# Value convolution of a window attention: from diagonal matmuls and VectorE taps to packed matmuls over four shifted copies

**Profiler page.** One profiled execution on the slowest core, in us unless ns is written; L12 is line 12 of the kernel. 1 busy time (PEld: TensorE's weight loads), 2 busy tenths in 40 slices (PEclk: granted clock), 3 DMA queues, 4 the chain that ended last, 5 costly groups with the idle time before them and its releaser, 6 DMA issues. The chain is left out here.

```text
span 10360.9 us, 196491 instructions
## 1 busy us (share of the span) xinstructions
PE 8035.1 (78%) x50752; PEld 4914.9 (47%) x50752; DVE 6953.0 (67%) x15735; ACT 4840.9 (47%) x11167; POOL 4806.1 (46%) x6816
## 2 busy tenths in 40 slices
PE   6888889898888988875666777777677777766783
PEld 3444444444444444433455555555555555554331
DVE  4666666666666666654677777777777777774664
ACT  4666676666666666662223233322333233322445
POOL 1222222222222222224777777777777777772000
PEclk8999999999999999996788888888888888877886
DMA  0000000000000000005777777777777777773105
GB/s 17 14 15 15 8 15 15 15 15 8 15 15 15 15 15 15 2 17 177 235 240 242 240 240 245 241 234 242 242 240 239 240 238 243 238 217 111 68 0 198
DMA packets 373935, 1256.89 MB, mean 121 GB/s; under 512 B 69400, under 2 KB 70936, under 8 KB 358424
## 3 DMA queue, kind: packets, MB, share of 16 engines
q0 software_dynamic: 284672, 950.76, 31.4%
q1 hardware_dynamic: 85640, 267.50, 6.8%
q10 hardware_dynamic: 2448, 25.69, 0.7%
HBM read 1057.55 MB, written 186.12 MB: 120 GB/s over the span
## 5 line engine op out<-in xcount | busy, mean ns | idle before, releaser
L286 POOL DMA_INDIRECT sa_got<-scratch_table,sa_idx x3456 | 3481.2, 1007 | 1158.5 <-issue 978.1
L957 POOL COPY at_kvsel<-at_kv 128x128 f32 x3136 | 1159.7, 370 | 2430.7 <-PE at_bank L1043 1245.1
L361 DVE SCALAR_TENSOR_TENSOR sa_got<-sa_got,sa_frac 128x256 f32<-128x256 f32 x3456 | 1468.5, 479 | 881.4 <-DMA sa_got<-scratch_table,sa_idx 807.9
L533 PE MATMUL sa_p_turn<-sa_ident,sa_smp 128*128 128x128 f32 x3536 | 724.7, 323 | 1068.3 <-DVE sa_smp L367 1021.2
L689 ACT ACTIVATE sa_samp<-sa_p_turn 128x384 f32<-128x384 f32 (+1 forms) x1200 | 578.6, 486 | 2004.7 <-PE sa_p_turn L533 2003.0
L1319 DVE SCALAR_TENSOR_TENSOR at_oimg<-at_vpad,at_taps,at_oimg (+1 forms) x1584 | 1107.6, 699 | 156.6 <-DVE at_oimg L1307 67.6
L533 PEld LDWEIGHTS sa_p_turn<-sa_ident,sa_smp 128*128 128x128 f32 x3536 | 478.9, 165 | 1288.9 <-issue 1270.1
L367 DVE SCALAR_TENSOR_TENSOR sa_smp<-sa_got,sa_frac 128x128 f32<-128x128 f32 x3456 | 1012.4, 348 | 40.9
L541 PE MATMUL sa_p_conv<-sa_samp,sa_wdcn 128*128 128x256 f32 x3744 | 971.3, 411 | 9.5 <-ACT sa_img L697 9.5
L1074 PE MATMUL at_bank<-at_vpad,at_diag 128*128 (+1 forms) x2016 | 876.1, 549 | 2.3 <-DVE at_vpad L1267 2.3
L1487 ACT ACTIVATE at_prob<-at_scores,at_nmax 128x256 f32<-128x256 f32 x1568 | 725.5, 470 | 269.6 <-DVE at_nmax L1291 268.3
(11 more groups left out here) (228 smaller groups left out, 14477.2 us busy)
## 6 DMA issues: line engine op xcount, KB each, us to landing
scratch_table<-sa_trow SPq DMA_DIRECT2D x416, 256.0 KB, 5.0
sa_got<-scratch_table,sa_idx POOLq DMA_INDIRECT x3456
at_padded<-in_x_pad SPq DMA_DIRECT2D x16, 1682.0 KB, 7.1
scratch_after<-at_z SPq DMA_DIRECT2D x16, 1568.0 KB, 5.6
sa_shared<-scratch_after SPq DMA_DIRECT2D x16, 1568.0 KB, 10.0
sa_xin<-scratch_after SPq DMA_DIRECT2D x64, 392.0 KB, 6.0
scratch_after<-sa_img ACTq DMA_DIRECT2D x16, 1568.0 KB, 7.8
qu_xin<-scratch_after SPq DMA_DIRECT2D x16, 1568.0 KB, 6.5
```

The costliest lines, as they stand in the source:

```text
L286: pool.indirect_dma_start(out=got[rows, slot, k, :], out_offset=None, in_=tables[j][:, :], in_offset=bass.IndirectOffsetOnAxis(ap=cells[ro ...
L361: last = dve.scalar_tensor_tensor(out=got[rows, slot, k, 0:2 * C], in0=got[rows, slot, k, 2 * C:4 * C], scalar=parts(tap)[:, 0:1], in1=got ...
L533: last = pe.transpose(p_turn[(j + t + g) % 2][:, k * TP:k * TP + m], smp[0:m, g, k, :], ident[0:m, 0:m])
L957: copy = pool.tensor_copy(kvsel[:, buf(odd, v), :, k, :], kv[:, bass.ds(src, 1), :, :].rearrange("c o t p -> c (o t) p"))
```

**Timings so far.**

- Time, median of 3 runs: 10367.54 us (10364.58 to 10372.51)
- The profiled execution: 10362.51 us, span 10360.9 us
- Busy share of the span: PE 78%, DVE 67%, ACT 47%, POOL 46%
- Attention (first 18 of 40 slices), PE busy tenths: 8 to 9
- Load of an input image (at_padded): 1682.0 KB, 7.1 us from issue to landing
- Store of an output image (scratch_after from at_z): 1568.0 KB, 5.6 us

**Task.**

```python
B, C, H, W = (16, 128, 56, 56)
QK, HEADS, NWIN, TOPK, MLPR = (128, 4, 7, 4, 3)
...
x = x + _dwconv(x, pos_w, pos_b)                     # 3x3, one filter per channel
y = _ln(xh, ln1_g, ln1_b)
qkv = y @ qkv_w + qkv_b
...
logits = jnp.einsum('bpc,bqc->bpq', q_win * SCALE, k_win)
_, idx = jax.lax.top_k(logits, TOPK)                 # 4 of 49 windows for each of 49
kv_sel = jax.vmap(lambda t, i: t[i])(kv_pix, idx)
...
att = jax.nn.softmax(jnp.einsum('bpqhd,bpkhd->bphqk', q_pix * SCALE, k_sel), axis=-1)
o = jnp.einsum('bphqk,bpkhd->bpqhd', att, v_sel).reshape(B, P2, W2, C)
lepe = _dwconv(v_img, lepe_w, lepe_b)                # 5x5, one filter per channel, of the values
o = (o + lepe) @ wo_w + wo_b
xh = xh + o
z = _ln(xh, ln2_g, ln2_b)
xh = xh + (gelu(z @ mlp_w1 + mlp_b1) @ mlp_w2 + mlp_b2)
```

**Patch.**

- The value image is stored to DRAM and read back, row by row, as four copies shifted by one pixel, with channels grouped so that 32 channels x 4 shifts fill the 128 partitions. One matmul with a 128 x 32 weight then sums four horizontal taps for 32 channels, and four of them, on four column groups of TensorE, cover all channels. Five such rounds a row do 20 taps; VectorE does the other five (the fifth column).
- The softmax division goes from ScalarE to VectorE.
- GpSimd reads its four window numbers first, then does the four copies.
- The buffers `diag5` and `x2` go, to make room: the second residual is kept in `x1`, and GpSimd's copy of the next image into `x1` waits for the end of the MLP (`fin`) and not for the second norm (`z`).

```diff
-DVE_TAPS = 16
-LAST_TAPS = 10
+SHIFTS = 4
+DVE_TAPS = 5
+WP = W + 4
+V4 = 12 * WP
+V4_USED = 11 * WP + W
...
+        v_img = nc.dram_tensor("scratch_values", [C, (H + 4) * WP], F32).ap()
...
-        diag5 = sb("diag5", [C, 25, C])
+        packed = sb("packed", [C, SHIFTS, 5, 32])
+        v4 = sb("v4", [C, 2, SHIFTS, V4])
...
-        x2 = sb("x2", [C, HW])
...
         def std2(c):
-            return x1[:, ck(c)]
+            return oimg[:, ck(c)]
...
+            def store_values(b, first=False):
+                sp.wait_ge(S["vpad"], at(NCK * (b + 1)))
...
+                sp.dma_start(v_img[:], vpad[:].rearrange("c h w -> c (h w)")).then_inc(S["vstored"], 16)
+
+            def load_values(b, r, first=False):
+                if r == 0:
+                    sp.wait_ge(S["vstored"], 16 * b + 16)
...
+                if not first:
+                    sp.wait_ge(S["v4"], 64 * (NCK * b + r))
...
+                sp.wait_ge(S["lepe"], at(NCK * b + max(0, r - 1)))
...
+                for k in range(SHIFTS):
+                    sp.dma_start(v4[32 * k:32 * k + 32, r % 2, :, 0:V4_USED],
+                                 v_img.rearrange("(g c) n -> c g n", g=SHIFTS)[:, :, r * WIN * WP + k:r * WIN * WP + k + V4_USED]).then_inc(S["v4"], 16)
+
             def serve(b, more):
+                for r in range(1, NWIN):
+                    load_values(b, r)
                 if more:
                     sp.wait_ge(S["x1"], at(NCK * (b + 2)))
                     load(b + 2)
                 choice(b + 1)
+                store_values(b + 1)
+                load_values(b + 1, 0)
                 store(b)
...
+                        src = [pool.value_load(chosen[0:1, bass.ds(r * (NWIN * TOPK) + (v * TOPK + k), 1)], min_val=0, max_val=NW - 1) for k in range(TOPK)]
                         for k in range(TOPK):
-                            src = pool.value_load(chosen[0:1, bass.ds(r * (NWIN * TOPK) + (v * TOPK + k), 1)], min_val=0, max_val=NW - 1)
-                            copy = pool.tensor_copy(kvsel[:, buf(odd, v), :, k, :], kv[:, bass.ds(src, 1), :, :].rearrange("c o t p -> c (o t) p"))
+                            copy = pool.tensor_copy(kvsel[:, buf(odd, v), :, k, :], kv[:, bass.ds(src[k], 1), :, :].rearrange("c o t p -> c (o t) p"))
...
                 for c in range(NCK):
-                    pool.wait_ge(S["z"], at(NCK * b + c + 1))
+                    pool.wait_ge(S["fin"], at(NCK * b + c + 1))
                     pool.wait_ge(S["x1"], at(NCK * (b + 1) + c + 1))
...
+            def lepe(b, r, odd, rounds):
+
+                for k in rounds:
+                    if k == 0:
+                        pe.wait_ge(S["v4"], 64 * (NCK * b + r) + 64)
                         pe.wait_ge(S["tapped"], at(DVE_TAPS * (NCK * b + r - 1) + 1))
...
+                    for g in range(SHIFTS):
+                        last = pe.matmul(bank[7][32 * g:32 * g + 32, 0:CPX], packed[:, g, k, :],
+                                         v4[:, odd, g, :].rearrange("c (h w) -> c h w", w=WP)[:, k:k + WIN, 0:W], start=(k == 0), stop=(k == 4))
+                    if k == 4:
+                        last.then_inc(S["lepe"], 1)
...
-                        if last and 1 <= v < NWIN - 1:
-                            taps = DVE_TAPS - LAST_TAPS
-                            lepe_last(b, range(LAST_TAPS + taps * (v - 1) // (NWIN - 2), LAST_TAPS + taps * v // (NWIN - 2)))
-                        if not last and v >= 1:
-                            taps = 25 - DVE_TAPS
-                            lepe(b, r + 1, range(DVE_TAPS + taps * (v - 1) // (NWIN - 1), DVE_TAPS + taps * v // (NWIN - 1)))
+                        if not last and v >= 2:
+                            lepe(b, r + 1, 1 - odd, [v - 2])
...
-            def invert(n, i):
+            def normalise(n, i):
                 dve.wait_ge(S["exp"], at(n + 1))
-                dve.wait_ge(S["pn"], at(n - 1))
                 dve.reciprocal(inv[:, i, :], tot[:, i, :]).then_inc(S["rec"], 1)
+                dve.wait_ge(S["rec"], at(n + 1))
+                for g in range(2):
+                    last = dve.tensor_scalar(prob[:, i, g, :], prob[:, i, g, :], inv[:, i, g:g + 1], None, ALU.mult)
+                last.then_inc(S["pn"], 1)
...
-                        tap(b, r, done, v)
-                        invert(n, buf(odd, v))
-                        for k in range(done + 1, end):
+                        for k in range(done, end):
                             tap(b, r, k, v)
+                        normalise(n, buf(odd, v))
...
-                        normalise(n, buf(odd, v))
```

More of the change, by code:

```diff
@@ L863, in attention_phase @@
         names = ("const zero log log2 posed tapped diag load conv x1 moved mean dev sq var std rn y kv kcopy vcopy vpad ysum qkm qkmc logit lcopy "
-                 "top topidx issue sel issue_pe q qc qrow s vt vtc nb exp rec pn pt ptc pv oc lepe lepe2 qb wo x2 mean2 dev2 sq2 var2 std2 rn2 z "
+                 "top topidx issue sel issue_pe q qc qrow s vt vtc nb exp rec pn pt ptc pv oc lepe v4 vstored qb wo x2 mean2 dev2 sq2 var2 std2 rn2 z "
                  "m1 gelu m2 fin stored chosen").split()
@@ L899, in _ @@
             for dst, src in ((ident, w["ident"]), (mean_of, w["mean_of"]), (vec, w["vec0"]), (taps3, w["taps3"]), (taps5, w["taps5"]),
+                             (packed, w["taps5_packed"]),
                              (wqkv, w["wqkv"]), (wo, w["wo"]), (w1, w["w1"]), (w2, w["w2"])):
@@ L906, in choice @@
                 sp.wait_ge(S["topidx"], at(b + 1))
+                sp.sem_inc(S["issue"], 1)
                 sp.wait_ge(S["sel"], at(NW * b))
+                sp.sem_inc(S["issue"], 1)
                 sp.dma_start(chosen[:].rearrange("o (w k) -> o w k", k=TOPK), top_at[:, 0:TOPK]).then_inc(S["chosen"], 16)
@@ L911, in store @@
                 sp.wait_ge(S["fin"], at(NCK * (b + 1)))
+                sp.sem_inc(S["issue"], 1)
                 sp.dma_start(out_img[bass.ds(b, 1)].rearrange("o c n -> (o c) n"), z[:]).then_inc(S["stored"], 16)
+            def store_values(b, first=False):
+                sp.wait_ge(S["vpad"], at(NCK * (b + 1)))
+                sp.sem_inc(S["issue"], 1)
+                if not first:
+                    sp.wait_ge(S["v4"], 64 * NCK * b)
+                    sp.sem_inc(S["issue"], 1)
+                sp.dma_start(v_img[:], vpad[:].rearrange("c h w -> c (h w)")).then_inc(S["vstored"], 16)
+            def load_values(b, r, first=False):
+                if r == 0:
+                    sp.wait_ge(S["vstored"], 16 * b + 16)
+                    sp.sem_inc(S["issue"], 1)
+                if not first:
+                    sp.wait_ge(S["v4"], 64 * (NCK * b + r))
+                    sp.sem_inc(S["issue"], 1)
+                sp.wait_ge(S["lepe"], at(NCK * b + max(0, r - 1)))
+                sp.sem_inc(S["issue"], 1)
+                for k in range(SHIFTS):
+                    sp.dma_start(v4[32 * k:32 * k + 32, r % 2, :, 0:V4_USED],
+                                 v_img.rearrange("(g c) n -> c g n", g=SHIFTS)[:, :, r * WIN * WP + k:r * WIN * WP + k + V4_USED]).then_inc(S["v4"], 16)
             def serve(b, more):
+                for r in range(1, NWIN):
+                    load_values(b, r)
                 if more:
                     sp.wait_ge(S["x1"], at(NCK * (b + 2)))
+                    sp.sem_inc(S["issue"], 1)
                     load(b + 2)
                 choice(b + 1)
+                store_values(b + 1)
+                load_values(b + 1, 0)
                 store(b)
@@ L924, in _ @@
             choice(0)
+            store_values(0, first=True)
+            load_values(0, 0, first=True)
             if B > 2:
@@ L928, in _ @@
             serve(B - 2, False)
+            for r in range(1, NWIN):
+                load_values(B - 1, r)
             store(B - 1)
@@ L972, in _ @@
         def _(pe):
-            for n in ("conv mean var kv qkm logit q s vt pt pv lepe lepe2 wo mean2 var2 m1 m2".split()):
+            for n in ("conv mean var kv qkm logit q s vt pt pv lepe wo mean2 var2 m1 m2".split()):
                 pe.sem_inc(S[n], START)
-            pe.wait_ge(S["diag"], 34)
-            pe.wait_ge(S["const"], 144)
+            pe.wait_ge(S["diag"], 9)
+            pe.wait_ge(S["const"], 160)
             def conv(b, c, taps):
@@ L1066, in weigh_values @@
                 last.then_inc(S["pv"], 1)
-            def lepe(b, r, taps, first=False):
-                for k in taps:
-                    if k == DVE_TAPS and not first:
+            def lepe(b, r, odd, rounds):
+                for k in rounds:
+                    if k == 0:
+                        pe.wait_ge(S["v4"], 64 * (NCK * b + r) + 64)
                         pe.wait_ge(S["tapped"], at(DVE_TAPS * (NCK * b + r - 1) + 1))
[L1074 to L1088, removed]
+                        pe.sem_inc(S["issue_pe"], 1)
+                    for g in range(SHIFTS):
[3 more added lines that the diff above has]
```

(41 more changed lines are left out.)

**Forecast.** The attention's window loop was taken as bound by TensorE's work in windows with convolution taps and by the scores-to-scores loop in light ones. Terms -160 - 40 + 60 + 15 + 15 = -110 us gave 10,255 us, range 10,130 to 10,390.

**Effect.** Run time stayed within half a per cent, up by 0.29%.

The changed kernel takes 10389.61 us (median of 18 runs, 10380.19 to 10401.92) against 10361.34 us (18 runs, 10349.58 to 10377.15): ratio 1.0029, 95% interval 1.0023 to 1.0035. It is slower by about 28 us, where 110 us less was forecast. The time lies just inside the range, on the wrong side of the kernel before.

What follows compares the result with a forecast made beforehand.

Steps and rivals of the forecast that it cites:

- this wait: GpSimd's copy into x1 waits for the MLP's end, delaying the next selection: some 4 us an image, 60 us slower.
- what the windows win: Attention window loop: 3.68 us a window against 3.93, some 12 us an image, 10 counted, 160 us for 16 images.
- the 2.9 us: GpSimd's selection at an image's start: 0.37 us a copy plus 0.36 us a number, four times.
- The value copies' wait: Row 1 of an image may wait 1 us an image for its value copies: 15 us slower.
- The window loop: Attention: two windows a row near 4.0 us, five at 3.55 us, so a row becomes about 25.8 us.
- A round: TensorE's value convolution: eight instructions, 0.9 to 1.1 us, five rounds a row replacing nine taps of 0.87 us each.
- The division on VectorE: Softmax in each window: two divisions, about 0.3 us each, fitting before the transposes.
- the shortest windows: Light windows, bound by the loop from scores to the next scores: not shortened from 3.49 us.
- The first row's taps: Taps of an image's first row, in the tail: from 7.6 to about 5 us, 40 us less.
- The first scores of all: First image's start: waits for the store and read of the values, about 15 us slower.

**Why the prediction was wrong.**

**The main cause** of the slower kernel is GpSimd's copy of the next image into the residual buffer x1, which waits for the MLP's end since one buffer was dropped. It stands in front of the next image's first selection on the same queue, so TensorE stands still for 9.26 us at the start of an image (7.18 us at the last; the first image has no such wait). That one line put into the kernel before made it 104 us slower (ratio 1.0102). Selecting two windows ahead of the copies took 61 us off the changed kernel (10328.57 us), and loading the value copies of an image's second row ahead of the store of the image before took another 57 (10271.22 us, ratio 0.9905).

**The steps that failed were two sizes, of much the same weight: this wait, and what the windows win.** The prediction named the wait and priced it at about 4 us an image, 60 us in all: the MLP's last residual addition (the finish), the copy, and 2.9 us for a selection. It measured 9.4 us in 14 images and 7.4 in the last, 139 us. The finish and the copy were right (0.68 and 0.56 us). Wrong was the 2.9 us, taken from an average in the middle of the loop. From the end of the copy into x1 to the end of the selection it is 7.5 us, 6.49 of them with GpSimd idle. Between two selections in the same row the idle time is often 2.17 us; some 4.3 us more pass here and once in the middle of an image, at a window that opens another pass of the row loop:

```profile
1656.47 1.00 POOL L996 COPY at_kvsel<-at_kv 128x128 f32 x4 [2.17 <-issue]
1664.01 1.00 POOL L996 COPY at_kvsel<-at_kv 128x128 f32 x4 [6.54 <-issue]
1667.17 1.00 POOL L996 COPY at_kvsel<-at_kv 128x128 f32 x4 [2.16 <-issue]
```

These lines are of the changed kernel's GpSimd; the second copy group is the first of the row loop's second pass, and an image's first selection comes after the jump back of the loop over images. The kernel before pays at the same place (3.28 us of idle time between its last copy into x1 and its first selection), but there it fell some 35 us ahead of the first scores. With only the copies' wait moved in that kernel, the path from the copy's end to the selection's end is 6.2 us: most of the 4.6 us that were missing come with the place, and some 1.3 with the order of the reads. The Trainium skill (Runtime: NRT & Kernel Launch, section Instruction fetch mechanics) says that a taken branch to a target outside the fetched pages stalls on a fetch of instructions. Fourteen images agree with that (6.46 to 6.61 us of idle time). The last image agrees less: its windows stand behind the loop over images, with no jump back ahead of them, and GpSimd is still idle for 4.56 us:

```profile
4407.13 1.00 POOL L996 COPY at_kvsel<-at_kv 128x128 f32 x4 [4.56 <-issue]
```

No run here took the jump away, so that the delay is the fetch is not shown.

**The order of the reads added little.** Putting each number's read just before its copy again gave about 20 us (10372.49 us), and 19 us with the two windows selected early. The prediction had no term for it.

**The value copies' wait was hidden.** The prediction allowed 1 us an image, 15 us, for the second row's copies. In the changed kernel TensorE never waited for them, because the selection made it later still. With two windows selected early it waited 69.2 us in all, 52 more than the 17.3 at the very first image, or 3.5 us an image. So two waits lay on top of each other, and removing either by itself gave half or next to nothing.

**TensorE's clock fell after the wait, and after a short one too.** Views of stretches by engine: kernel before, then the changed kernel. The columns are us, busy time of PE, PEld, DVE, ACT and POOL, granted clock, DMA share, GB/s:

```profile
1860.00:1868.00 8.00, 6.24 (x32) 3.29 (x32) 4.52 (x8) 2.51 (x8) 1.68 (x5) 0.91 0.49 203
```

```profile
1868.00:1872.00 4.00, 4.00 (x14) 1.98 (x15) 1.52 (x5) 1.29 (x5) 1.00 (x4) 0.56 0.96 192
```

After 9.26 us of standing still the granted clock is 0.56 in the next 4 us, mostly the lower of its two levels (1.2 GHz), and six matmuls of the next convolution take 3.40 us where they took 2.49 us in the kernel before. With two windows selected early TensorE stands still for only 1.99 us at this place, and the same six matmuls still take 3.59 us. So this loss is not the price of the long wait alone.

**The window loop was right in kind, half in sum.** The prediction had a row of seven windows at 25.8 us. From the last window's scores of one row to those of the next, three rows of one image (first scores at 1860.16 us before, at 1868.00 after) fell from 27.1 to 25.9 us, but the last two only from 26.4 to 25.7, and the row with GpSimd's long idle time in the middle of the image became 0.5 us longer (29.6 to 30.1). The prediction took the saving from the mean of all windows, 3.93 us, as if every row could give it. So the windows of an image won about 6.2 us and not 10: 92 us in the first 15 images. The last image lost 13.7 us, as said below, so all windows together won 79 us where 160 were counted.

A round, the eight instructions that add four taps for all channels, was estimated at 0.9 to 1.1 us and takes 0.96. That was partly luck: the estimate came from another group that ran a little over twice as fast as in series, and by that ratio a round would take about 1.6 us. Eight instructions in series would take 3.3 us, by 2.49 us for six of the same 448 columns. The Trainium skill (TensorEngine Tiling (Array Packing), section Tiling Modes, Key Properties) says that different tiles can load weights and multiply in parallel; these numbers agree, at about 3.5 times the series rate. The division on VectorE, predicted at 0.3 us a half, takes 0.31 us, and the shortest windows stay at 3.49 us, as predicted. The first row's taps gave 2.9 us an image, 44 us, where 40 were counted.

**Prologue, last image and end.** The first scores of all come 9.4 us later (173.9 and not 164.5 us), where 15 were counted. The last image has no next image whose first convolution TensorE could fit in. From its first scores to its last it took 170.03 us, and takes 183.77. The prediction had no term for that. Views of this stretch, before and after, in the same columns:

```profile
4410.00:4580.00 170.00, 136.62 (x1528) 74.13 (x1529) 117.80 (x247) 130.64 (x387) 68.82 (x188) 0.98 0.03 11
```

```profile
4408.00:4592.00 184.00, 132.53 (x1645) 67.80 (x1645) 102.85 (x270) 87.59 (x293) 50.51 (x193) 0.84 0.23 48
```

TensorE was busy for 80% of it before and is for 72% after, and its granted clock is 0.84 and not 0.98. Where its eight score matmuls take 1.13 us and not 0.66, as at the lower level, a window takes 4.85 us (scores at 4493.47 and 4498.32 us) and not 3.49. With two windows selected early and the second row's copies loaded ahead, the clock there is 0.93 and the stretch takes 175.98 us. Why the clock fell there is open; no run isolates it.

The account of the profiled executions then closes: 9 us at the start, 79 less in the windows, 139 for the waits, 44 less for the first rows' taps, and some 14 less elsewhere between images (in five of 15 passages, cause open) put the last scores of all 12 us later. The last group of the attention's MLP starts 15.7 us later (4656.5 and not 4640.8 us). Some 8 us more lie behind it, in layers that the change doesn't touch; single runs of either kernel spread by 22 to 28 us.

**What to carry to other kernels.**

When a buffer is dropped to make room, follow who waits for it, and what else stands behind that waiter on its queue: here a copy that costs 0.56 us held up a selection that TensorE needed. Price such a wait from the place where it occurs, with the loop's jump and the first instructions after it, not from an average in the middle of the loop. When removing the main wait gives back only half, look for a second wait that it hid. And look at the last pass by itself: without the next image's work, TensorE's granted clock was 0.84 there and the windows got longer, not shorter.

**What was not expected of the hardware.**

GpSimd's idle time before a selection is often 2.2 us in a row and about 6.5 us at the two places where a loop begins another pass. Four numbers read in a row leave GpSimd idle for about 2.2 us, while a read between two copies shows only 0.37 us: from the end of the copy into x1 to the end of the first selection it is 7.5 us with the reads first, and 6.2 us in the kernel before with only the copies' wait moved. And TensorE's granted clock was 0.60 in the 4.3 us after it had stood still for 1.99 us.
